# A fused eight-layer kernel: three scratch loads get another outermost dimension, and a LayerNorm moves by half a step

## The chip, the cores and the metric
The kernel runs on one core of a Trainium2 chip. The metric is the device time of one execution in microseconds. TensorE is called PE, VectorE DVE, ScalarE ACT, GpSimd POOL, and SyncE, which issues most DMAs, SP.

## The reference, cut to what matters
Eight sub-layers run one after the other on x of 4 x 512 x 128 floats. Each one normalizes x, computes, normalizes the result and adds it to x:

```python
x = x + _layernorm(_L0_attn_ref(_layernorm(x), ...))   # 16 heads of 8, T5 bias
x = x + _layernorm(_L0_ffn_ref(_layernorm(x), ...))    # two layers of local attention and gated MLP
x = x + _layernorm(_L1_attn_ref(_layernorm(x), ...))   # linear attention
x = x + _layernorm(_L1_ffn_ref(_layernorm(x), ...))    # mixture of experts
x = x + _layernorm(_L2_attn_ref(_layernorm(x), ...))   # relative positions in q, k and v
x = x + _layernorm(_L2_ffn_ref(_layernorm(x), ...))    # mixture of experts
x = x + _layernorm(_L3_attn_ref(_layernorm(x), ...))
x = x + _layernorm(_L3_ffn_ref(_layernorm(x), ...))    # butterfly MLP
```

Three of them are touched. L0 attention is `softmax(q k^T * scale + bias[h]) v`. The MLP of the L0 FFN is

```python
h = shift_token(x)
h = (h - mu) / jnp.sqrt(var + 1e-05) * lg + lb
h = h @ w1 + b1
a, g = jnp.split(h, 2, axis=-1)
x = x + (a * gelu(g)) @ w2 + b2
```

L2 attention adds, to the scores of a query i and a key j, a term of q and one of k taken from tables at `clip(j - i, -31, 31) + 31`, and adds to the output the attention weights summed by that clipped distance, times a table.

## The kernel before
One function builds each sub-layer. Engines run their own instruction streams and wait on semaphores. A DMA adds 16 to its semaphore when all has landed.

**L0 attention (`l0_attn`).** q and k are split into three bf16 parts each and stored in DRAM (`qk3`). For each head SP loads 48 rows of 2048 bf16 (4 KB) for q and 48 for k: six combinations of parts with 8 rows each. `load_parts` (line 182) does it in three DMAs (`PART_RUNS`: three, two and one combination), so six DMAs a head for q and k, and one for a band of the bias (line 304). The source pattern has the 8 rows of the head outermost and the combinations second. There are two slots, so a head's loads are issued when the head before the last is done with its scores, one head ahead of use.

**L0 FFN (`l0_ffn`).** Eight batch-layers (2 layers x 4 batches, `lb`) pass through a software pipeline of 64 steps, eight to a batch-layer. All engines walk the same steps; a table (`F_SIDE`) says in which step and which half of it PE does a side product and ACT or DVE reads it. In a step PE does: scores, side work of part 0, transposes of the step before, values of the one before that, every second step a projection (line 1230), side work of part 1. DVE does: maximum and subtraction (`mx`, line 963, `sd`, line 982), and then the rest in a fixed order. For each batch-layer, counted from its first step, statistics are taken in step 13, POOL raises the variance to the power -0.5 in step 14 (line 122), DVE normalizes in step 15 (`hn`, line 115), PE turns the result in step 15 (`hnT`, line 1163), and the g products come in step 16. POOL meanwhile does the rotary products of later batch-layers (`ct`, line 907, `st`, line 912).

**L2 attention (`l2_attn`).** 16 heads, eight steps each (`PAIRS`), two tiles of 128 x 512 scores a step. The relative terms are shifted by one column from row to row. That shift is done by DRAM: a tile is stored with rows of one pitch and loaded with rows of another (`skewed`).
- For q: `q_store(h)` writes `staged` (128 rows of 6144 bytes) to `qband`, and `q_load(h)` (line 2624) reads it back skewed into `qb`, 768 KB. POOL multiplies and adds `kb` (`combine`, lines 2716 and 2718), and DVE adds `qb` to the scores (line 2769).
- For the attention weights: `p_store` writes the bands of `pr` to `pband`, and `s_load(n)` (line 2650) reads them skewed into `sb`, 128 rows of 3072 bytes, 384 KB, twice a head. POOL masks (`cut`, line 2723), DVE turns (`st`, line 2784), PE multiplies (line 2957).

Each of these loads is four DMAs, one for each batch's 32 partitions. SP issues everything in one order written out by steps: in step 0 of a head a `p_store`, `q_load(h+1)` and `q_store(h+2)`, in step 3 an `s_load` and the next head's `qs` and `ks` (lines 2595 to 2599), in step 4 keys, in step 7 the second `s_load`.

Of the kernel before, what the change touches and what calls it, by code (L numbers as in the profile page):

```python
# [14 lines left out]
B = 4  # L15
# [7 lines left out]
HEADS, HD = 16, 8  # L23
# [152 lines left out]
def load_parts(queue, dst, parts, h, sem, is_q):  # L176

    size = parts.shape[1] * parts.shape[2]
    for first, count, q_part in PART_RUNS:
        off = (q_part if is_q else 0) * size + h * HD * parts.shape[2]  # L180
        src = bass.AP(parts.tensor, parts.offset + off, [[parts.shape[2], HD], [0 if is_q else size, count], [1, parts.shape[2]]])
        queue.dma_start(dst[first * HD:(first + count) * HD], src).then_inc(sem, 16)
# [534 lines left out]
def window_mask():  # L717
# [19 lines left out]
F_ROTATE = {-8: 0, -6: 1, -4: 2, -2: 3}  # L737
F_SUM, F_MLP_SUMS, F_MLP_POWER, F_MLP_LN, F_BIAS, F_OUT, F_FINAL_SUMS, F_FINAL = 11, 13, 14, 15, 15, 20, 21, 22
F_FIRST, F_LAST = -8, F_FINAL


def l0_ffn(nc, xs, c, w):
# [14 lines left out]
    with ExitStack() as ctx:  # L757
# [90 lines left out]
        with nc.Block() as block:  # L848
# [34 lines left out]
            def _(g):  # L883
# [5 lines left out]
                for step in steps():  # L889
                    lb = due(step, F_MLP_POWER)  # L890
                    if lb is not None:
# [34 lines left out]
            def _(v):  # L926
# [21 lines left out]
                for step in steps():  # L948
# [29 lines left out]
                    if live(step):  # L978
                        v.wait_ge(m["mx_ready"], step + 1)
                        if step >= 2:  # L980
                            v.wait_ge(m["t_ps"], step - 1)
                        v.tensor_tensor(sd[:, u, :, :, :], scored, mx[:, u, :, :].unsqueeze(3).broadcast_to([P, 2, 2, P]),
                                        ALU.subtract).then_inc(m["sd_ready"], 1)
                    lb = due(step, F_MLP_LN)
                    if lb is not None:
                        ln.normalize(v, ch, lambda t: ht[:, t, :], lambda t: hn[:, t, :])
                        ch.wait()
                        v.sem_inc(m["hn_ready"], 1)
                    lb = due(step, F_BIAS)
# [29 lines left out]
                    for offset, t in F_ROTATE.items():  # L1019
                        lb = due(step, offset + 1)  # L1020
                        if lb is not None:
                            n, k = lb * NT + t, t % 2
                            v.wait_ge(m["ct_ready"], n + 1)
                            v.wait_ge(m["st_ready"], n + 1)
                            v.tensor_tensor(st[:, k, :, :], ct[:, k, :, :], st[:, k, :, :], ALU.add).then_inc(m["sum_ready"], 1)
                    lb = due(step, F_MLP_SUMS)
                    if lb is not None:
# [1222 lines left out]
def l2_attn(nc, xs, c, w, scratch):  # L2250
# [4 lines left out]
    with ExitStack() as ctx:  # L2255
# [319 lines left out]
        with nc.Block() as block:  # L2575
            @block.sync
            def _(sp):
# [28 lines left out]

                def skewed(band, b, offset, step, width):

                    pitch = width + GRP
                    return bass.AP(band.tensor, band.offset + b * GRP * pitch + offset, [[pitch + step, GRP], [1, width]])  # L2610

                def q_store(h):
                    sp.wait_ge(m["l_ready"], ROUND["q", h, 3])
                    if h >= QBAND_RING:
                        before = h - QBAND_RING
                        sp.wait_ge(qband_read[before % 2], 16 * B * (before // 2 + 1))
                    sp.dma_start(qband[h % QBAND_RING][:, 0:ROW], staged[h % 2][:, :, :].rearrange("p a n -> p (a n)")).then_inc(q_stored[h % QBAND_RING], 16)

                def q_load(h):
                    sp.wait_ge(q_stored[h % QBAND_RING], 16 * (h // QBAND_RING + 1))  # L2620
                    if h >= 2:
                        sp.wait_ge(m["nm_ready"], PAIRS * (h - 1))
                    for b in range(B):
                        sp.dma_start(qb[h % 2][b * GRP:(b + 1) * GRP, :, :].rearrange("p a n -> p (a n)"),
                                     skewed(qband[h % QBAND_RING], b, GRP - 1, -1, ROW)).then_inc(qband_read[h % 2], 16)

                def p_store(o):
                    n, u = o // 2, 4 * (o % 2)
                    sp.wait_ge(m["p_ready"], 4 * o + 4)
                    if n >= PBAND_RING and o % 2 == 0:  # L2630
                        before = n - PBAND_RING
                        sp.wait_ge(s_read[before % 2], 16 * B * (before // 2 + 1))
                    dst = pband[n % PBAND_RING][:, GRP:].rearrange("p (a c) -> p a c", c=BAND)
# [10 lines left out]
                def s_load(n):  # L2644
                    for o in (2 * n, 2 * n + 1):
                        sp.wait_ge(p_stored[o % PR_RING], p_stores(o))
                    if n >= 2:
                        sp.wait_ge(m["st_ready"], n - 1)
                    for b in range(B):
                        sp.dma_start(sb[n % 2][b * GRP:(b + 1) * GRP, :, :].rearrange("p a n -> p (a n)"),  # L2650
                                     skewed(pband[n % PBAND_RING], b, 1, 1, HROW)).then_inc(s_read[n % 2], 16)

# [34 lines left out]
            def _(g):  # L2687
# [23 lines left out]
                def combine(h):  # L2711

                    g.wait_ge(qband_read[h % 2], 16 * B * (h // 2 + 1))
                    g.wait_ge(m["l_ready"], ROUND["k", h, KEY_ROUNDS - 1])
# [5 lines left out]
                def cut(n):  # L2720

                    g.wait_ge(s_read[n % 2], 16 * B * (n // 2 + 1))
                    g.tensor_tensor(sb[n % 2][:, :, 0:GRP], sb[n % 2][:, :, 0:GRP], inside.unsqueeze(1).broadcast_to([P, NB // 2, GRP]),
# [934 lines left out]
```

## Time and profile before

| | |
|---|---|
| three runs | 2168.96, 2169.95, 2165.56 us, median 2168.96 |
| the profiled execution | 2168.96 us, its span 2167.2 us |
| mean granted TensorE clock | 0.900 |
| PE busy | 1763.1 us (81%) |
| PE weight loads busy | 1296.3 us (60%) |
| DVE busy | 1644.3 us (76%) |
| ACT busy | 1066.7 us (49%) |
| POOL busy | 839.5 us (39%) |
| DMA | 129.45 MB in 133848 packets |

The span is the time from the first to the last instruction of the profiled execution. Busy times overlap, so they don't add up to it. The granted clock is the share of TensorE's full speed that it was given.

### The profile page before, as it was taken

The numbers are of one execution on the slowest core, as the hardware profiler recorded it, in microseconds if no ns is written. First come the engines' busy times: TensorE is split into PE (matmuls) and PEld (weight loads), VectorE is DVE, ScalarE is ACT, GpSimd is POOL, SyncE is SP. The second block draws the span as 40 slices with busy tenths as digits, with TensorE's granted clock in tenths as the row PEclk, the third lists the DMA queues.
The fourth block names the chain that finished last, engine by engine and source line by source line (L and its number), as shares of the span: only waits on it lengthen the run. The fifth ranks groups of instructions, "written<-read, shape, count | busy, mean of one in ns | idle before, by whom it ended". The sixth has DMA issues, their size and how long they took to land. (4 is left out here: it accounts for less than half of the span.)

```text
span 2167.2 us, 46455 instructions
## 1 busy us (share of the span) xinstructions
PE 1763.1 (81%) x16408; PEld 1296.3 (60%) x16408; DVE 1644.3 (76%) x3948; ACT 1066.7 (49%) x2023; POOL 839.5 (39%) x632
## 2 busy tenths in 40 slices
PE   6999974889888875599999568888877589996656
PEld 4777761555555652378888435565554378885434
DVE  6999996776777756789999857999999742225674
ACT  5888862555555421144555335666665233332632
POOL 3000006765555501134545345545554139802111
PEclk9999996999999996689999767999997779997877
DMA  4111102100000000000000185666665250000000
GB/s 122 56 56 47 47 16 76 35 19 19 18 19 19 19 1 5 13 13 26 25 25 12 18 255 149 160 175 168 154 160 129 54 207 20 19 0 7 1 1 23
DMA packets 133848, 129.45 MB, mean 60 GB/s; under 512 B 79797, under 2 KB 110363, under 8 KB 132914
## 3 DMA queue, kind: packets, MB, share of 16 engines
q1 hardware_dynamic: 132754, 126.80, 21.5%
q8 instruction: 101, 1.65, 0.3%
q10 hardware_dynamic: 928, 0.47, 0.1%
q14 instruction: 65, 0.53, 0.1%
HBM read 78.59 MB, written 40.81 MB: 55 GB/s over the span
## 5 line engine op out<-in xcount | busy, mean ns | idle before, releaser
L2848 ACT ACTIVATE l2a_pr<-l2a_ps_s,l2a_nm 128x512 f32<-128x512 f32 x256 | 174.3, 686 | 129.7 <-DVE l2a_nm L2771 129.5
L529 ACT ACTIVATE l0a_pr<-l0a_sm,l0a_nm 128x512 f32<-128x512 f32 x256 | 185.6, 726 | 43.7 <-DVE l0a_nm L398 42.3
L398 DVE CUSTOM_DVE_ANT_0 l0a_sm<-l0a_ps_s,l0a_tb 128x512 f32<-128x512 f32 x256 | 174.9, 684 | 21.6 <-PE l0a_ps_s L613 15.0
L2771 DVE TENSOR_REDUCE l2a_nm<-l2a_ps_s 128x2 f32<-128x1024 f32 x128 | 156.7, 1224 | 4.4
L2778 DVE STREAM_TRANSPOSE l2a_tt<-l2a_pr 128x1024 f32<-128x1024 f32 x128 | 157.9, 1234 | 0.6 <-ACT l2a_pr L2848 0.6
L621 PE MATMUL l0a_ps_p<-top_c_ident,l0a_pr 128*128 128x128 f32 x1024 | 155.5, 274 | 0.0
L1703 POOL TENSOR_TENSOR l1f_h<-l1f_lm,l1f_sg 128x512 f32<-128x512 f32 x72 | 93.0, 1291 | 152.0 <-DVE l1f_lm L1769 75.9
L621 PEld LDWEIGHTS l0a_ps_p<-top_c_ident,l0a_pr 128*128 128x128 f32 x1024 | 128.6, 141 | 22.0 <-issue 0.9
L2102 ACT ACTIVATE l2f_h<-l2f_ps_h 128x512 f32<-128x512 f32 x128 | 76.7, 600 | 132.1 <-PE l2f_ps_h L1615 126.1
L1831 ACT ACTIVATE l1f_csb<-l1f_ps_c,l1f_b3e 128x512 f32<-128x512 f32 x128 | 88.3, 690 | 102.8 <-PE l1f_ps_c L1615 94.0
L2069 DVE SCALAR_TENSOR_TENSOR l2f_acc<-l2f_ps_y,l2f_comb,l2f_acc 128x128 f32<-128x128 f32 x112 | 31.5, 344 | 133.6 <-PE l2f_ps_y L2143 133.6
L1143 PE MATMUL l0f_ps_side<-l0f_wqkv,l0f_hT 128*128 128x512 f32 x192 | 108.3, 655 | 15.6 <-ACT l0f_hT L1054 9.5
L2143 PEld LDWEIGHTS l2f_ps_y<-l2f_w2T,l2f_h 128*128 128x128 f32 x1024 | 119.1, 192 | 2.8
L2143 PE MATMUL l2f_ps_y<-l2f_w2T,l2f_h 128*128 128x128 f32 x1024 | 119.3, 275 | 0.0
L907 POOL TENSOR_TENSOR l0f_ct<-l0f_raw,l0f_cos_scaled 128x1024 f32<-128x1024 f32 x32 | 75.8, 2370 | 107.6 <-ACT l0f_raw L1067 81.7
L2944 PE MATMUL l2a_ps_o<-l2a_tt,l2a_vd 128*32 128x256 f32 (+7 forms) x1472 | 112.9, 350 | 0.0
L923 POOL TENSOR_TENSOR l0f_rn<-l0f_ss,top_c_half 128x16 f32<-128x16 f32 x32 | 95.0, 2970 | 43.6 <-DVE l0f_ss L1007 43.2
L613 PE MATMUL l0a_ps_s<-l0a_ks,l0a_qs 65*128 65x512 bf16 x256 | 99.5, 389 | 9.4 <-issue 7.4
L2915 PE MATMUL l2a_ps_s<-l2a_ks,l2a_qs 65*32 65x480 bf16 (+12 forms) x960 | 100.1, 315 | 0.0
L349 POOL COPY l0a_vh<-l0a_va 128x128 f32 x14 | 4.1, 294 | 243.9 <-PE l0a_ps_o L632 243.9
L2914 PE MATMUL l2a_ps_s<-l2a_ks,l2a_qs 65*32 65x128 bf16 (+13 forms) x896 | 82.2, 285 | 14.9 <-ACT l2a_pr L2848 14.7
L406 DVE COPY l0a_pT<-l0a_ps_p 128x512 f32<-128x512 f32 x128 | 87.9, 687 | 0.0
(535 smaller groups left out, 5059.0 us busy)
## 6 DMA issues: line engine op xcount, KB each, us to landing
l_qband<-l2a_staged SPq DMA_DIRECT2D x16, 768.0 KB, 5.9
l2a_qb<-l_qband SPq DMA_DIRECT2D x64, 192.0 KB, 3.7
l2a_sb<-l_pband SPq DMA_DIRECT2D x128, 96.0 KB, 2.2
l0a_tb<-l_bias SPq DMA_DIRECT2D x16, 448.0 KB
l2a_ks<-l_k SPq DMA_DIRECT2D x16, 384.0 KB
l_pband<-l2a_pr SPq DMA_DIRECT2D x32, 192.0 KB, 3.4
l_pband<-l2a_pr SPq DMA_DIRECT2D x32, 144.0 KB, 2.0
l2f_upw<-in_L_ffn_up_weights SPq DMA_DIRECT2D x9, 512.0 KB, 11.6
```

The costliest lines, as they stand in the source:

```text
L398: v.tensor_tensor_reduce(sm[j % 4][:, :], ps_s[j % 2][:, :], tb[slot][:, off:off + N][:, ::-1], -1.0, 3e38, ALU.add, ALU.min, nm[:, j % 4: ...
L529: a.activation(pr[j % 4][:, :], sm[j % 4][:, :], ACT.Exp, bias=nm[:, j % 4:j % 4 + 1], scale=-1.0).then_inc(m["p_ready"], 1)
L613: pe.matmul(ps_s[j % 2][:, :], qs[slot][:, b * N + it * P:b * N + (it + 1) * P], ks[slot][:, b * N:(b + 1) * N], start=True, stop=True).th ...
L621: last = pe.transpose(ps_p[j % 4][:, tile(k)], pr[j % 4][:, tile(k)], ident[:, :])
L923: g.tensor_tensor(rn[:, u, :], ss[:, u, :], c["half"][:, :], ALU.pow).then_inc(m["rn_ready"], 1)
L1143: last = pe.matmul(bank[:, :], hT[:, tile(t)], wqkv[:, l, i * F_INNER:(i + 1) * F_INNER], start=True, stop=True)
L2143: last = pe.matmul(ps_y[b % 2][:, t, :], h[b % 2][:, k, t * P:(t + 1) * P], w2T[slot][:, k, :], start=(k == 0), stop=(k == FC - 1))
L2771: v.tensor_reduce(nm[:, g % 2, :], ps_s[g % 2][:, :, :], AX, ALU.max, negate=True).then_inc(m["nm_ready"], 1)
L2778: v.transpose(tt[n % 2][:, u * NB:(u + 2) * NB, :].rearrange("p (u k) i -> p u (k i)", u=2), pr[g // 2 % PR_RING][:, 2 * (g % 2):2 * (g % ...
L2848: a.activation(pr[slot][:, 2 * (g % 2) + u, :], ps_s[g % 2][:, u, :], ACT.Exp, bias=nm[:, g % 2, u:u + 1], accum_out=rs[:, n % 2, 2 * (g % ...
L2915: last = pe.matmul(out[:, 0:N - right], q, keys(0, right, N), start=True, stop=True)
L2944: last = pe.matmul(ps_o[n % 2][GRP * g:GRP * (g + 1), (lo - a0) * GRP:(hi - a0) * GRP], vd[h % 2][:, v, k, :], tt[n % 2][:, block:block + ...
```

## The change
Three things are edited.
- In `load_parts` the two outer dimensions of the source change places. The rows of q and of k then lie in another order on the partitions, the same one for both, so their product is the same sum.
- In L2 attention the four DMAs of `q_load` and of `s_load` become one, whose source has the batch as its outermost dimension, then the 32 rows. The counts on which others wait change with it.
- In the L0 FFN the constant for the power is dropped and the normalize is due in step 14, late in DVE's order of that step, instead of in step 15 behind the subtraction. The power stays in step 14. `hnT` moves from part 1 to part 0 of step 15.

```diff
-        src = bass.AP(parts.tensor, parts.offset + off, [[parts.shape[2], HD], [0 if is_q else size, count], [1, parts.shape[2]]])
+        src = bass.AP(parts.tensor, parts.offset + off, [[0 if is_q else size, count], [parts.shape[2], HD], [1, parts.shape[2]]])
...
-    (12, 0, "rT", 0), (13, 0, "h", 0), (15, 1, "hnT", 0),
+    (12, 0, "rT", 0), (13, 0, "h", 0), (15, 0, "hnT", 0),
...
-F_SUM, F_MLP_SUMS, F_MLP_POWER, F_MLP_LN, F_BIAS, F_OUT, F_FINAL_SUMS, F_FINAL = 11, 13, 14, 15, 15, 20, 21, 22
+F_SUM, F_MLP_SUMS, F_MLP_LN, F_BIAS, F_OUT, F_FINAL_SUMS, F_FINAL = 11, 13, 14, 15, 20, 21, 22
...
-                    lb = due(step, F_MLP_POWER)
+                    lb = due(step, F_MLP_LN)
...
-                    lb = due(step, F_MLP_LN)
-                    if lb is not None:
-                        ln.normalize(v, ch, lambda t: ht[:, t, :], lambda t: hn[:, t, :])
-                        ch.wait()
-                        v.sem_inc(m["hn_ready"], 1)
                     lb = due(step, F_BIAS)
...
                             v.tensor_tensor(st[:, k, :, :], ct[:, k, :, :], st[:, k, :, :], ALU.add).then_inc(m["sum_ready"], 1)
+                    lb = due(step, F_MLP_LN)
+                    if lb is not None:
+                        ln.normalize(v, ch, lambda t: ht[:, t, :], lambda t: hn[:, t, :])
+                        ch.wait()
+                        v.sem_inc(m["hn_ready"], 1)
                     lb = due(step, F_MLP_SUMS)
...
-                def skewed(band, b, offset, step, width):
+                def skewed(band, offset, step, width):
 
                     pitch = width + GRP
-                    return bass.AP(band.tensor, band.offset + b * GRP * pitch + offset, [[pitch + step, GRP], [1, width]])
+                    return bass.AP(band.tensor, band.offset + offset, [[GRP * pitch, B], [pitch + step, GRP], [1, width]])
...
-                    for b in range(B):
-                        sp.dma_start(qb[h % 2][b * GRP:(b + 1) * GRP, :, :].rearrange("p a n -> p (a n)"),
-                                     skewed(qband[h % QBAND_RING], b, GRP - 1, -1, ROW)).then_inc(qband_read[h % 2], 16)
+                    src = skewed(qband[h % QBAND_RING], GRP - 1, -1, ROW)
+                    sp.dma_start(qb[h % 2][:, :, :].rearrange("p a n -> p (a n)"), src).then_inc(qband_read[h % 2], 16)
...
-                    for b in range(B):
-                        sp.dma_start(sb[n % 2][b * GRP:(b + 1) * GRP, :, :].rearrange("p a n -> p (a n)"),
-                                     skewed(pband[n % PBAND_RING], b, 1, 1, HROW)).then_inc(s_read[n % 2], 16)
+                    sp.dma_start(sb[n % 2][:, :, :].rearrange("p a n -> p (a n)"), skewed(pband[n % PBAND_RING], 1, 1, HROW)).then_inc(s_read[n % 2], 16)
...
-                    g.wait_ge(qband_read[h % 2], 16 * B * (h // 2 + 1))
+                    g.wait_ge(qband_read[h % 2], 16 * (h // 2 + 1))
...
-                    g.wait_ge(s_read[n % 2], 16 * B * (n // 2 + 1))
+                    g.wait_ge(s_read[n % 2], 16 * (n // 2 + 1))
```

## Rows read from the trace of the kernel before

**Rows 1.** Windows: the loop of L2 attention and one of its heads
```profile
core 0: us, PE busy (x) PEld busy (x) DVE busy (x) ACT busy (x) POOL busy (x), PEclk, DMA share, GB/s
...
1308.00:1705.00 397.00, 323.10 (x5155) 216.27 (x5154) 377.46 (x508) 239.53 (x645) 195.16 (x155) 0.91 0.59 151
1552.90:1576.75 23.85, 19.87 (x335) 13.76 (x332) 23.17 (x32) 15.12 (x41) 12.88 (x10) 0.96 0.61 160
```

**Rows 2.** Windows of 1 us: part loads, FFN weights, q_store; same columns
```profile
33.00:34.00 1.00, 0.00 (x0) 0.00 (x0) 0.00 (x0) 0.00 (x0) 0.00 (x0) 0.50 0.51 146
...
339.00:340.00 1.00, 0.00 (x0) 0.00 (x0) 0.96 (x8) 0.00 (x0) 0.50 (x1) 0.50 1.02 421
...
1582.00:1583.00 1.00, 1.00 (x26) 0.87 (x28) 0.97 (x3) 0.82 (x3) 0.00 (x0) 1.00 0.94 381
```

**Rows 3.** Tile l0a_qs and SP's timeline in L0 attention: start, us, what
```profile
L613 PE MATMUL l0a_ps_s<-l0a_ks,l0a_qs x256: 381/382/631, 36.7 to 303.6; 65*128 65x512 bf16 x128
...
29.40 2.12 SPq L182 DMA_DIRECT2D l0a_qs<-l_qk  x3
...
53.15 2.13 SPq L182 DMA_DIRECT2D l0a_qs<-l_qk  x3
...
69.75 2.10 SPq L182 DMA_DIRECT2D l0a_qs<-l_qk  x3
```

**Rows 4.** DMA issues: count, KB each, median us from issue to landing
```profile
l2a_qb<-l_qband SPq DMA_DIRECT2D x64, 192.0 KB, 3.7
l2a_sb<-l_pband SPq DMA_DIRECT2D x128, 96.0 KB, 2.2
```

**Rows 5.** SP's timeline in one head of L2 attention
```profile
1576.78 1.79 SPq L2624 DMA_DIRECT2D l2a_qb<-l_qband  x4
...
1586.15 0.42 SPq L2595 DMA_DIRECT2D l2a_qs<-l_q  x1
...
1589.35 0.59 SPq L2605 DMA_DIRECT2D l2a_rvt<-l_rv  x1
1594.27 0.37 SPq L2642 DMA_DIRECT2D l_pband<-l2a_pr  x1
```

**Rows 6.** Timeline of the readers: the same head, then the loop's end
```profile
1585.63 1.27 POOL L2716 TENSOR_TENSOR l2a_qb<-l2a_qb,l2a_masks 128x512 f32<-128x512 f32 x1 [8.88 <-ACT l2a_kb L2836]
...
1593.38 0.73 POOL L2723 TENSOR_TENSOR l2a_sb<-l2a_sb,l2a_masks 128x256 f32<-128x256 f32 x1
...
1599.19 0.94 DVE L2784 STREAM_TRANSPOSE l2a_st<-l2a_sb 128x768 f32<-128x768 f32 x1
...
1699.85 1.71 SPq L2650 DMA_DIRECT2D l2a_sb<-l_pband  x4
...
1703.44 0.73 POOL L2723 TENSOR_TENSOR l2a_sb<-l2a_sb,l2a_masks 128x256 f32<-128x256 f32 x1 [4.74 <-DMA l2a_sb<-l_pband]
```

**Rows 7.** Timelines of DVE, POOL and PE, steps 14 and 15 of a batch-layer
```profile
627.88 0.43 DVE L1017 TENSOR_TENSOR l0f_on<-l0f_ps_o,l0f_rr 128x256 f32<-128x256 f32 x1
...
630.21 3.17 DVE L115 TENSOR_SCALAR l0f_hn<-l0f_ht,l0f_ln_mean_var,l0f_ln_rstd 128x128 f32<-128x128 f32 x4
...
628.24 2.36 POOL L907 TENSOR_TENSOR l0f_ct<-l0f_raw,l0f_cos_scaled 128x1024 f32<-128x1024 f32 x1 [1.71 <-ACT l0f_raw L1067]
...
629.67 0.60 PE L1205 MATMUL l0f_ps_p<-top_c_ident,l0f_sd 128*128 128x128 f32 x4
...
631.81 1.02 PE L1143 MATMUL l0f_ps_side<-l0f_wqkv,l0f_hT 128*128 128x512 f32 x2
633.58 0.63 PE L1163 MATMUL l0f_ps_side<-top_c_ident,l0f_hn 128*128 128x128 f32 x4 [0.75 <-DVEq L988]
```

**Rows 8.** Tile l0f_hn, and DVE's timeline at the stage's end
```profile
L115 DVE TENSOR_SCALAR l0f_hn<-l0f_ht,l0f_ln_mean_var,l0f_ln_rstd x32: 333/346/1308, 463.7 to 809.5; 128x128 f32<-128x128 f32 x32
...
806.81 1.11 DVE L115 TENSOR_SCALAR l0f_yn<-l0f_r,l0f_last_ln_mean_var,l0f_last_ln_rstd 128x128 f32<-128x128 f32 x4 [1.12 <-POOL l0f_last_ln_rstd L122]
...
808.68 1.11 DVE L115 TENSOR_SCALAR l0f_hn<-l0f_ht,l0f_ln_mean_var,l0f_ln_rstd 128x128 f32<-128x128 f32 x4
```

More of the change, by code:

```diff
@@ L2615, in q_store @@
                         before = h - QBAND_RING
-                        sp.wait_ge(qband_read[before % 2], 16 * B * (before // 2 + 1))
+                        sp.wait_ge(qband_read[before % 2], 16 * (before // 2 + 1))
                     sp.dma_start(qband[h % QBAND_RING][:, 0:ROW], staged[h % 2][:, :, :].rearrange("p a n -> p (a n)")).then_inc(q_stored[h % QBAND_RING], 16)
@@ L2631, in p_store @@
                         before = n - PBAND_RING
-                        sp.wait_ge(s_read[before % 2], 16 * B * (before // 2 + 1))
+                        sp.wait_ge(s_read[before % 2], 16 * (before // 2 + 1))
                     dst = pband[n % PBAND_RING][:, GRP:].rearrange("p (a c) -> p a c", c=BAND)
```

## The prediction
> **What bounds the kernel now.** I read the profile's page first: the span is 2167.2 us, the profiled execution took 2168.96 us, which is also the median of the three runs, so 1.76 us lie around the span and everything below is added to 2168.96. No engine is busy throughout, so I looked at the three stages that the change touches by themselves. The longest effect can come from L2 attention, which is bound by DVE: 377 of 397 us over the loop, 23.17 of 23.85 us in one head [rows 1]. There the DMA engines are no side matter: share 0.61 over a head, at 160 GB/s. Next I read the DMA views: one-microsecond windows for how many engines a transfer uses [rows 2], the issue times on SP [rows 3, 5], the landings [rows 4], and the readers of the loads [rows 6]. For the LayerNorm I read the timelines of three engines beside each other [rows 7, 8].
>
> **The transfers, and on how many engines they run.** In the window of 33 to 34 us only the part loads of L0 attention move, whose source has 8 as its outermost size. The DMA share is 0.51 and the rate 146 GB/s [rows 2]. Loads and stores of 128 partitions reach a share of 1.02 and 0.94 and 421 and 381 GB/s [rows 2]. So a source with 8 outermost uses 8 of the 16 engines, and they are full. One engine then moves 146/(0.51 x 16) = 17.9 GB/s at the least and 421/(1.02 x 16) = 25.8 GB/s at the most. I take it that what holds for 8 holds for smaller outermost sizes, which no row shows by itself: after the change the part loads have 3 and 2 outermost (the third still 8), and the merged loads of L2 attention have B = 4. They would run on 3, 2 and 4 engines.
>
> The Trainium skill says the same and gives the way to 4: in "DMA: Bandwidth & Descriptors", section "Why a DMA increments its semaphore by 16 and not by 1", the number of engines is the largest number up to 16 that divides the slowest dimension of both sides, and the lowest-numbered engines are used. The row's factor of 8 agrees. The same page, under "Rules for kernel authors", speaks for the merge: many small transfers are to be coalesced, and two transfers to disjoint partition groups are better one transfer of 128 partitions. By that rule alone the merged loads would cost nothing, which is the third rival below.
>
> **Part 1, the part loads of L0 attention (line 182).** The loads of a head come once in some 17 us (from 53.15 to 69.75 it is 16.6), a whole head ahead of use [rows 3]. On the busiest engine the q and k parts of a head are now 2 x (8 + 8 + 1) = 34 rows of 4 KB, 139 KB, where they are 12 rows, 49 KB, now: 5.4 to 7.8 us for 1.9 to 2.7. With the bias this still fits in 17 us, so heads 2 to 15 cost nothing; their cover is the head of scores that runs meanwhile. Head 0 has no cover: its part loads issue from 29.4 us on and the first score starts at 36.7 [rows 3]. The longer transfer shows by 3.5 to 5.1 us, less what hides under the issue. I take +3 us, with 0 and +5 as ends.
>
> **Part 2, the LayerNorm of the L0 FFN.** Nothing is added or removed but order: the normalize of four tiles moves from the middle of step 15 to the end of step 14 on DVE, and PE turns it (hnT) before, not after, the transposes, values, projection and v product of that step. I followed one batch-layer [rows 7]; three more repeat it. Now DVE ends step 14 at 628.31, does the maximum and subtraction of step 15, and normalizes from 630.21 in 3.17 us, though the same four take 1.11 us where POOL rests: single ones go from 333 to 1308 ns [rows 8]. Two of them last as long as the two instructions of POOL's st, which runs then, so DVE and POOL take turns. After the change the normalize would start at 628.31, 0.07 us behind the start of ct (628.24, 2.36 us). So it ends at about 633.4 all the same, and DVE stands from 628.3 instead of from 630.2. Behind it are queued the maximum and subtraction, which run ahead of it today (between 628.31 and 630.21), so DVE is late by these. PE is worse off: hnT comes at 633.5 as before, but the transposes, values, projection and v product, which run from 629.67 to 632.83 now, wait behind it. The scores of step 16, which follow hnT today, come after all of these, and the hT copy and the q product after the scores: 3.2 us of PE work and a handover to ACT and back, +3.4 us. This alignment is there in four of the eight batch-layers; in the first DVE is 0.3 us ahead of ct, and I count about half; in the others POOL has no rotation or DVE has the final norm anyway: 4 x 3.4 + 1.5 = 15. At the end of the stage something comes back: the last normalize starts at 808.68 behind the final norm and addition of the batch before (from 806.81 on) [rows 8]; ahead of them it is ready some 2.5 us sooner, and all that follows is a chain. Some of the 15 may lie in waits that are there anyway, so I take +10 us; ends -5 and +16. The earlier g products gain nothing, as they stay in step 16.
>
> **Part 3, the skewed loads of L2 attention (lines 2624 and 2650).** A head needs one load of 768 KB and two of 384 KB, now 12 DMAs of 192 or 96 KB that land in 3.7 and 2.2 us [rows 4]. Removed are 9 issues a head of about 0.45 us [rows 5], but SP has idle stretches of several us in each head [rows 5] and DVE is the bound: gain nothing. The cost is in the four engines. The 1.57 MB are 393 KB an engine: 15.2 us a head at 25.8 GB/s, 22.0 at 17.9. The rest of the traffic goes to all 16: the mean share of 0.61 over 23.85 us is 14.6 us [rows 1], and the skewed loads are 1.57 of 3.82 MB of it (160 GB/s over the head), 6.0 us, so 8.6 us remain. The sum on engines 0 to 3 is 23.8 to 30.6 us against the head's 23.85. I take 22 GB/s, between the two: 17.9 + 8.6 = 26.5, +2.65 us for each of some 15 heads, 40 us.
>
> Is there slack that hides it? For one load, yes. A load of qb is issued at 1576.78 and the combine that reads it starts at 1585.63, set by ACT's kb; behind it on POOL come the v factors and the cut at 1593.38, and DVE needs that at 1599.19 [rows 5, 6]. So the load may land 5 us late. But once the four engines hold more than a head's time of work, the backlog grows from head to head until a wait takes it up: first the head's qs and ks (issued at 1586.15, behind two skewed loads in the same queues), then the cut. What is late next is PE at the head's first scores, then DVE, which has 0.7 us of idle time in a head now. The pr stores, which exp waits for three buffers later, have four of a head's eight steps, 12 us, and come last. At the loop's start qs and ks of head 0 lie behind q_load(0): 24 more rows of 6 KB, 147 KB, on each of the four engines, 5.7 us at the least, of which I count 2.6; at its end the last load is exposed (issued 1699.85, cut at 1703.44 [rows 6]): 98 KB an engine, 4.5 us where 25 KB take 1.1, of which 1 us of issue comes back: +2.4. Together 5. Part 3 is +45 us, with ends 0 and +110.
>
> **Sum.** 2168.96 + 3 + 10 + 45 = 2227 us.
>
> **The rivals.**
> - The four engines hold out: at 25.8 GB/s the sum is 23.8 us a head, just inside 23.85. For it speaks the rate in full windows, against it that the part loads stay at 17.9. Only the ends cost: 2168.96 + 3 + 10 + 5 = 2187.
> - They are slow: 17.9 GB/s, 30.6 us a head, 15 x 6.75 = 101: 2168.96 + 4 + 12 + 101 + 5 = 2291. The long waits of SP for stored pr would add to it. For it speaks that 17.9 is the one rate that rows show for a source with few outermost rows.
> - The merged loads and part loads still spread over 16 engines, so the change of their shape does nothing: only the FFN counts, 2168.96 + 10 = 2179. Against it stands the share of 0.5.
> - Faster: the loads stay hidden and the normalize slips in ahead of ct. It decides at 0.07 us: if DVE's step 14 ends before POOL's ct starts, the first pieces take 0.34 us each, and the 3.17 us shrink toward 1.11 in up to five batch-layers, and with 2.5 us at the end that is up to 5 x 2.06 + 2.5 = 13 us, some 11 of it likely: 2158. Against it: in all four middle batch-layers the order was the same.
>
> **How the numbers follow.** Chances: forecast 0.55, engines hold out 0.17, slow engines 0.16, spread over 16 0.05, faster 0.07. The time is that of the likeliest, 2227. The range goes from 2178, which leaves out the faster case, to 2300, which takes in the slow rate; beyond lie waits that pile up. A measurement tells 0.2%, 4.3 us, from no change. Faster by more: 0.07. Within: 0.05, from the low ends of the FFN with hidden loads. Slower: 0.88.
>
> **What the changed profile would show.** L2 attention: one DMA of 768 KB landing in 8 us or more and of 384 KB in 4 or more; stretches with a DMA share of 0.25; over 25 us from head to head; PE waiting for ks or POOL for sb and qb by DMA. L0 attention: first score near 40 us, and share near 0.15 in the part loads. L0 FFN: the normalize as long as 5 us, hnT ahead of the transposes, steps 15 and 16 longer by 3 us. I would be wrong if the merged loads land in 4 us, or if DVE still takes 23.85 us a head.

## The result and the profile after

The changed kernel takes 2233.14 us (median of four runs, 2231.03 to 2235.13), the kernel before 2169.45 us (four runs beside them, 2165.56 to 2170.36). The ratio is 1.0297, with an interval of 1.028 to 1.0315. The forecast was 2227 us.

The span grew from 2167.2 to 2229.3 us. Taken from the first to the last busy instruction of each stage in the two traces (for L0 attention the table has the two ends, for the others the length):

| stage | before, us | after, us | difference |
|---|---|---|---|
| L0 attention | 0.7 to 329.3 | 0.7 to 333.2 | +3.9 |
| L0 FFN | 499.0 | 516.4 | +17.4 |
| L2 attention | 498.9 | 541.3 | +42.4 |
| all others together | | | -1.6 |

Three stages carry it all. I go through them in that order, and then take the change apart.

**L0 attention.** The tile of the scores, and windows of 1 us in the part loads (us, busy time of PE, PEld, DVE, ACT, POOL, clock, DMA share, GB/s):
```profile
L613 PE MATMUL l0a_ps_s<-l0a_ks,l0a_qs x256: 381/382/634, 40.6 to 307.5; 65*128 65x512 bf16 x128
```
```profile
33.00:34.00 1.00, 0.00 (x0) 0.00 (x0) 0.00 (x0) 0.00 (x0) 0.00 (x0) 0.61 0.30 88
34.00:35.00 1.00, 0.00 (x0) 0.00 (x0) 0.00 (x0) 0.00 (x0) 0.00 (x0) 0.50 0.27 98
```
The first score starts at 40.6 us, 3.9 us later than before [rows 3], and the last one starts 3.9 us later as well (307.5 against 303.6). So heads 1 to 15 cost nothing. The share fell from 0.51 to about 0.3: fewer engines work at the same time [rows 2], though more than the 0.15 that was forecast.

**L0 FFN.** Step 14 and 15 of the batch-layer that answers to [rows 7]: DVE, POOL and PE of the kernel after (start, us, what, idle before it):
```profile
642.46 0.42 DVE L1012 TENSOR_TENSOR l0f_on<-l0f_ps_o,l0f_rr 128x256 f32<-128x256 f32 x1
642.80 5.12 DVE L115 TENSOR_SCALAR l0f_hn<-l0f_ht,l0f_ln_mean_var,l0f_ln_rstd 128x128 f32<-128x128 f32 x4
```
```profile
642.81 2.35 POOL L907 TENSOR_TENSOR l0f_ct<-l0f_raw,l0f_cos_scaled 128x1024 f32<-128x1024 f32 x1 [1.70 <-ACT l0f_raw L1067]
645.13 2.46 POOL L912 TENSOR_TENSOR l0f_st<-l0f_raw,l0f_sin_scaled 128x512 f32<-128x512 f32 x2
```
```profile
643.32 1.09 PE L1149 MATMUL l0f_ps_side<-top_c_ident,l0f_qk 128*128 128x128 f32 x8
648.13 1.09 PE L1163 MATMUL l0f_ps_side<-top_c_ident,l0f_hn 128*128 128x128 f32 x4 [3.72 <-DVEq L1025]
649.01 1.06 PE L1205 MATMUL l0f_ps_p<-top_c_ident,l0f_sd 128*128 128x128 f32 x4
...
652.92 0.38 PE L1187 MATMUL l0f_ps_s<-l0f_mask,l0f_identb 128*128 128x256 bf16 x2
```
Two more lines of PE from the kernel before, behind its hnT of [rows 7]:
```profile
634.05 0.38 PE L1187 MATMUL l0f_ps_s<-l0f_mask,l0f_identb 128*128 128x256 bf16 x2
...
636.96 1.10 PE L1143 MATMUL l0f_ps_side<-l0f_wqkv,l0f_hT 128*128 128x512 f32 x2 [1.35 <-ACT l0f_hT L1054]
```
The tile of hn in the kernel after, and the windows around PE's standstill:
```profile
L115 DVE TENSOR_SCALAR l0f_hn<-l0f_ht,l0f_ln_mean_var,l0f_ln_rstd x32: 333/1262/2473, 465.8 to 830.9; 128x128 f32<-128x128 f32 x32
```
```profile
583.87:642.80 58.93, 49.99 (x464) 32.96 (x468) 40.60 (x68) 29.77 (x48) 31.76 (x17) 0.97 0.07 17
644.50:648.00 3.50, 0.00 (x0) 0.00 (x0) 3.43 (x4) 0.59 (x2) 3.09 (x3) 0.94 0.00 0
648.00:649.00 1.00, 0.87 (x4) 0.90 (x5) 0.89 (x2) 0.00 (x0) 0.00 (x0) 0.50 0.00 0
649.00:650.00 1.00, 1.00 (x6) 0.67 (x4) 1.00 (x2) 0.74 (x1) 0.00 (x0) 0.50 0.00 0
650.00:651.00 1.00, 1.00 (x17) 0.94 (x16) 1.00 (x2) 0.63 (x2) 0.00 (x0) 0.50 0.00 0
```
The normalize lasts 5.12 us: its first instruction ends with POOL's ct, the next two with the two of st. PE turns qk and then stands 3.72 us before hnT, where before it stood 0.75 [rows 7]. The scores of step 16 start 5.0 us after the end of the normalize (647.92 to 652.92). In the kernel before they follow hnT at once, 0.67 us after that end (633.38 to 634.05). That is 4.3 us a batch-layer. From one normalize to the next it is 58.93 us here and 54.44 there (575.77 to 630.21). The windows show a part that the forecast had not counted: after the standstill the granted clock is 0.50, the lower of the two levels (1.2 of 2.4 GHz), for three microseconds, and four transposes take 1.06 us in place of 0.60 [rows 7].

The whole stage splits into the two parts, first before, then after:
```profile
330.60:829.60 499.00, 405.65 (x3680) 261.89 (x3680) 344.31 (x661) 235.23 (x373) 268.75 (x146) 0.94 0.10 24
```
```profile
334.50:850.90 516.40, 413.16 (x3680) 269.10 (x3680) 352.36 (x661) 234.97 (x373) 268.49 (x146) 0.92 0.10 23
```
PE's idle time grew by 9.9 us, and its waits for hn alone by 10.0 (from 14.8 in eight to 24.8 in eight); its other waits kept their size. The other 7.5 us are busy time: the same 3680 matmuls take longer, at a lower mean clock.

**L2 attention.** The windows that answer to [rows 1] and [rows 2]:
```profile
1330.00:1727.00 397.00, 317.93 (x4828) 211.06 (x4828) 349.43 (x467) 224.83 (x605) 190.65 (x143) 0.86 0.48 146
...
1586.00:1587.00 1.00, 1.00 (x18) 0.76 (x12) 1.00 (x2) 0.26 (x2) 0.00 (x0) 1.00 0.24 92
1587.00:1588.00 1.00, 0.64 (x6) 0.47 (x5) 1.00 (x2) 1.00 (x3) 0.00 (x0) 1.00 0.27 111
```
The DMA share is lower (0.48 for 0.59) and yet the DMA engines are what is waited for. In 142 of the 397 windows of 1 us the share is 0.20 or more and under 0.30, against 9 before: four of sixteen engines work. In the windows shown each moves 92/(0.24 x 16) = 24.0 to 111/(0.27 x 16) = 25.7 GB/s, near the fast end of the range and above the 17.9 of the part loads. Over all of the 142, which also hold shorter packets, the median is 21.5. DVE is no longer full: 349 of 397 us, 377 before.

SP's timeline of that head, and its readers:
```profile
1577.05 0.57 SPq L2624 DMA_DIRECT2D l2a_qb<-l_qband  x1
1577.72 1.28 SPq L2617 DMA_DIRECT2D l_qband<-l2a_staged  x1
...
1585.04 3.58 SPq L2595 DMA_DIRECT2D l2a_qs<-l_q  x1
1588.67 2.42 SPq L2596 DMA_DIRECT2D l2a_ks<-l_k  x1
1591.14 0.30 SPq L2599 DMA_DIRECT2D l2a_ks<-l_g  x1
...
1602.90 0.64 SPq L2624 DMA_DIRECT2D l2a_qb<-l_qband  x1
```
```profile
1592.67 1.27 POOL L2713 TENSOR_TENSOR l2a_qb<-l2a_qb,l2a_masks 128x512 f32<-128x512 f32 x1 [9.07 <-DMA l2a_qb<-l_qband]
...
1600.42 0.72 POOL L2720 TENSOR_TENSOR l2a_sb<-l2a_sb,l2a_masks 128x256 f32<-128x256 f32 x1
```
```profile
1601.18 0.98 DVE L2781 STREAM_TRANSPOSE l2a_st<-l2a_sb 128x768 f32<-128x768 f32 x1 [1.34 <-POOL l2a_sb L2720]
```
```profile
1600.51 0.23 PE L2907 MATMUL l2a_ps_s<-l2a_ks,l2a_qs 65*32 65x32 bf16 x4 [2.41 <-DMA l2a_ks<-l_g]
```
The load issued at 1577.05 lets the combine start 15.6 us later, where it used to start 8.9 us after the issue, on ACT's word [rows 5, 6]. The cut behind it ends at 1601.14 and DVE waits 1.34 us for it. PE's first scores wait for ks. Over the stage (line waited for: us in all, times, longest):
```profile
POOL l2a_qb L2713 <- DMA l2a_qb<-l_qband: 134.2, 14, 12.4
POOL l2a_sb L2720 <- DMA l2a_sb<-l_pband: 58.1, 18, 6.6
```
```profile
DVE l2a_st L2781 <- POOL l2a_sb L2720: 19.7, 11, 3.9
```
```profile
PE l2a_ps_s L2907 <- DMA l2a_ks<-l_g: 44.3, 14, 9.5
```
The stores share these engines. Landings in us, last column (before: 5.9 and 3.4), and SP's wait for stored pr:
```profile
l_qband<-l2a_staged SPq DMA_DIRECT2D x16, 768.0 KB, 15.8
...
l_pband<-l2a_pr SPq DMA_DIRECT2D x32, 192.0 KB, 7.6
```
```profile
SPq L2647 <- DMA l_pband<-l2a_pr: 74.8, 16, 5.8
```
An `s_load` reads what a `p_store` wrote, so SP waits for the store before it issues the load: 74.8 us in 16 waits, where the kernel before has one of 1.2. All that stands behind in SP's order, `q_load`, qs and ks among it, is issued later by that.

From the first combine to the last, 15 heads, it is 1328.34 to 1723.25, 26.33 us a head, where it was 1303.24 to 1658.80, 23.70. That makes 39.4 us. The loop's start took 4.1 us more (78.9 for 74.8) and its end 1.1 us less (67.4 for 68.5).

### The profile page after: what moved, and what is told of

The parts are those of the page before. It is cut to its first block and busy times, and to the rows that moved or that the text cites. A ratio compares the mean times of both kernels' runs of the same rounds, so it can differ in the third digit from the quotient of the medians.

```text
span 2229.3 us, 46311 instructions
## 1 busy us (share of the span) xinstructions
PE 1787.1 (80%) x16408; PEld 1312.2 (59%) x16408; DVE 1655.6 (74%) x3948; ACT 1064.4 (48%) x2023; POOL 839.8 (38%) x632
## 5 line engine op out<-in xcount | busy, mean ns | idle before, releaser
L2941 PE MATMUL l2a_ps_o<-l2a_tt,l2a_vd 128*32 128x256 f32 (+7 forms) x1472 | 117.8, 363 | 0.0
L963 DVE TENSOR_REDUCE l0f_mx<-l0f_ps_s 128x4 f32<-128x512 f32 x64 | 44.1, 690 | 62.6 <-PE l0f_ps_s L1194 60.4
## 6 DMA issues: line engine op xcount, KB each, us to landing
l2f_upw<-in_L_ffn_up_weights SPq DMA_DIRECT2D x9, 512.0 KB, 11.3
```

What stands on the lines that cost most here:

```text
L2941: last = pe.matmul(ps_o[n % 2][GRP * g:GRP * (g + 1), (lo - a0) * GRP:(hi - a0) * GRP], vd[h % 2][:, v, k, :], tt[n % 2][:, block:block + ...
```

## The experiments

Each stands on the kernel before, with the edit that is shown; experiment 9 has the merged load of qb besides. "+x us" is the ratio's distance from 1 times 2168.

**1. The part loads alone.**
```diff
-        src = bass.AP(parts.tensor, parts.offset + off, [[parts.shape[2], HD], [0 if is_q else size, count], [1, parts.shape[2]]])
+        src = bass.AP(parts.tensor, parts.offset + off, [[0 if is_q else size, count], [parts.shape[2], HD], [1, parts.shape[2]]])
```


> The kernel before with the part loads of L0 attention alone changed (combinations outermost). Theory (few engines, only head 0 exposed): L0 attention ends 3 to 5 us later, +4 us in all, and nothing from head 2 on. Rival (each head's loads are late): +1 us or more a head, +15 us. Rival (still all on 8 engines): 0.


Measured: 1.0014 (1.0005 to 1.0024), +3.0 us. The stage is 3.7 us longer and the first score starts at 40.4:
```profile
L613 PE MATMUL l0a_ps_s<-l0a_ks,l0a_qs x256: 381/382/634, 40.4 to 307.2; 65*128 65x512 bf16 x128
```
It is the start of the stage and nothing else.

**2. The LayerNorm alone, both moves.**
```diff
-    (12, 0, "rT", 0), (13, 0, "h", 0), (15, 1, "hnT", 0),
+    (12, 0, "rT", 0), (13, 0, "h", 0), (15, 0, "hnT", 0),
...
-F_SUM, F_MLP_SUMS, F_MLP_POWER, F_MLP_LN, F_BIAS, F_OUT, F_FINAL_SUMS, F_FINAL = 11, 13, 14, 15, 15, 20, 21, 22
+F_SUM, F_MLP_SUMS, F_MLP_POWER, F_MLP_LN, F_BIAS, F_OUT, F_FINAL_SUMS, F_FINAL = 11, 13, 14, 14, 15, 20, 21, 22
...
+                    lb = due(step, F_MLP_LN)
+                    if lb is not None:
+                        ln.normalize(v, ch, lambda t: ht[:, t, :], lambda t: hn[:, t, :])
...
```


> The kernel before with the LayerNorm of the L0 FFN alone moved (normalize at the end of step 14, hnT in part 0 of step 15). Theory (DVE held by POOL's ct, PE held behind DVE): +15 to +18 us, all between the start and the end of the L0 FFN. Rival (what the changed kernel lost there came from a later start or the PE clock): under +8 us.


Measured: 1.0091 (1.0078 to 1.0104), +19.7 us; the stage takes 516.3 us, +17.3. The 32 instructions of the normalize take 32.7 us in all, as in the changed kernel, and 21.5 us before.

**3. One of the two moves.** First DVE's alone: the constant and the moved lines of experiment 2, while hnT stays in part 1. Then PE's alone, with the normalize in the middle of step 15:
```diff
-    (12, 0, "rT", 0), (13, 0, "h", 0), (15, 1, "hnT", 0),
+    (12, 0, "rT", 0), (13, 0, "h", 0), (15, 0, "hnT", 0),
```


> The kernel before with the normalize alone at the end of step 14; PE still turns hn in part 1 of step 15, behind the transposes, values, projection and v product. Both moves together cost 18.4 us over the whole kernel and 17.3 us in the stage. Theory A (PE's order costs: hn comes no sooner and the four groups of PE work wait behind it): with PE's old order most of the cost is gone, +3 to +7 us, which is what DVE loses because the maximum and subtraction of step 15 start behind the normalize. Rival B (DVE's own time costs: the four instructions last 5.1 us in place of 3.2, in steps of 1.29 us like the two instructions of POOL's ct and the two of st): +12 to +18 us with either order of PE. Both expect the first normalize instruction at 2.4 us in the middle batch-layers.

> The kernel before with hnT alone moved from part 1 to part 0 of step 15; DVE normalizes in the middle of step 15 as before, in 3.2 us. Theory A (PE's order costs): hnT waits for hn until about 633.5 us in the batch-layer of 628 us, and transposes, values, projection and v product wait behind it, +10 to +18 us over the kernel. Rival B (DVE's time costs): DVE has its old order, so at most +2 to +6 us.


Measured: DVE's move 1.004 (1.0028 to 1.0053), +8.7 us, stage +8.0. PE's move 1.0135 (1.012 to 1.015), +29.3 us, stage +29.1. PE's hnT, first with DVE's move alone, then with PE's move alone:
```profile
638.50 0.63 PE L1163 MATMUL l0f_ps_side<-top_c_ident,l0f_hn 128*128 128x128 f32 x4 [0.79 <-DVEq L1025]
```
```profile
647.06 0.69 PE L1163 MATMUL l0f_ps_side<-top_c_ident,l0f_hn 128*128 128x128 f32 x4 [3.73 <-DVEq L988]
```
The stage in both, DVE's move first:
```profile
331.90:838.90 507.00, 413.98 (x3680) 267.75 (x3680) 353.37 (x661) 235.49 (x373) 269.54 (x146) 0.92 0.10 24
```
```profile
330.60:858.70 528.10, 414.64 (x3680) 270.81 (x3680) 348.47 (x661) 235.59 (x373) 270.66 (x146) 0.91 0.09 23
```
PE's order is the larger cause: the same 3.7 us standstill comes with hnT in part 0 and not without. DVE's move costs 8 us by itself; given the early hnT it takes 12 us off (29 to 17), since hn is ready sooner. Both sizes expected were too low, by 2 and by 11 us, but the order of the two is that of theory A, and rival B falls: DVE's time alone does not give 12 us. The reason that theory A gave for DVE's share, a late maximum and subtraction, is not shown: with DVE's move alone PE idles no longer than before (93.0 us for 93.4), and all 8 us are busy time of the same matmuls, 413.98 for 405.65 us, at the lower mean clock. With PE's move alone 20.1 us are idle time and 9.0 busy time. What brings the clock down where hnT hardly waits stays open.

**4. Another form for the normalize, at the old place and at the new one.**
```diff
+    def normalize_stt(self, v, chain, src, dst, n=NT):
+
+        v.wait_ge(self.rstd_ready, self.n)
+        for t in range(n):
+            chain.mark(v.scalar_tensor_tensor(out=dst(t), in0=src(t), scalar=self.mv[:, t, 0:1],
+                                              in1=self.rstd[:, t:t + 1].broadcast_to([P, D]), op0=ALU.subtract, op1=ALU.mult))
...
-                        ln.normalize(v, ch, lambda t: ht[:, t, :], lambda t: hn[:, t, :])
+                        ln.normalize_stt(v, ch, lambda t: ht[:, t, :], lambda t: hn[:, t, :])
```


> The kernel before with the same normalize written as a scalar_tensor_tensor (the reciprocal deviation broadcast as second tensor) in place of a tensor_scalar, at its old place. Theory (DVE's tensor_scalar and POOL's tensor_tensor take turns, the other form does not): each of the four takes 0.2 to 0.5 us beside POOL's st too, the normalize 0.8 to 2.0 us in place of 3.17, DVE is free 1.2 to 2.3 us sooner in five batch-layers, and the kernel takes 3 to 10 us less (0.995 to 0.999). Rival (the turns are about the access to memory as such, whatever the form): single ones still take 1.3 us, and the time is within 2 us of before.

> Both moves of the L0 FFN as in the change (normalize at the end of step 14, hnT in part 0 of step 15), with the normalize written as a scalar_tensor_tensor. It tells the order from the turns with POOL. If the whole cost of the two moves (18.4 us) comes from the turns, hn is ready some 3.5 us sooner and nothing is left of the cost: -8 to +3 us against before. If the order costs by itself, +8 to +18 us remain, though the four instructions take less than 2 us. If this form takes turns with POOL as well, the cost stays at 15 to 19 us.


Measured: at the old place 1.0006 (0.9996 to 1.0017), no change to tell; at the new one 1.0082 (1.0069 to 1.0095), +17.8 us, as with the old form. The tile in both:
```profile
L122 DVE SCALAR_TENSOR_TENSOR l0f_hn<-l0f_ht,l0f_ln_mean_var,l0f_ln_rstd x32: 338/350/1357, 465.9 to 813.7; 128x128 f32<-128x128 f32 x32
```
```profile
L122 DVE SCALAR_TENSOR_TENSOR l0f_hn<-l0f_ht,l0f_ln_mean_var,l0f_ln_rstd x32: 337/1319/2537, 461.4 to 828.8; 128x128 f32<-128x128 f32 x32
```
The theory fell: this form takes turns with POOL just the same, single ones up to 1357 and 2537 ns. Its second tensor is read from SBUF. The Trainium skill says in "SBUF — State Buffer", section "Who interferes with whom", that a DVE instruction with two SBUF inputs contends with a GpSimd instruction that reads SBUF, as one in a mode that uses both ports does, and that whoever comes first has the ports for the whole instruction; these rows agree. So the edit gave one kind of contention for another, and what the order costs without the turns stays open.

**5. hnT the other way, one place later.**
```diff
-    (12, 0, "rT", 0), (13, 0, "h", 0), (15, 1, "hnT", 0),
+    (12, 0, "rT", 0), (13, 0, "h", 0), (16, 0, "hnT", 0),
```


> The kernel before with hnT moved the other way: from part 1 of step 15 to part 0 of step 16, behind the scores of step 16. If each place that hnT stands earlier in PE's queue costs because PE stands still until hn is there (idle until DVE 14.8 us in all before, 36.6 us with hnT alone one part earlier), a later place gives some of the 14.8 us back: -4 to -12 us, and the idle time before hnT is under 5 us. Rival (the gate products that follow hnT are late in their turn, and the chain of the feed-forward behind them): within 3 us of before, or slower by up to 8.


Measured: 1.0 (0.9986 to 1.0013). PE's idle time before hnT:
```profile
  DVEq L988: 7.9, 1
```
One wait of 7.9 us is left of 14.8 us in eight, and the time is the same: the rival was right. So PE's 0.75 us before hnT were free in the kernel before; a likely reason is that 3 us later PE waits 1.35 us for ACT's hT copy anyway. Here a standstill costs only where it makes something late that is waited for.

**6. The load of qb merged, alone.** `merged` is the pattern of the change, with the batch outermost.
```diff
+                    return bass.AP(band.tensor, band.offset + offset, [[GRP * pitch, B], [pitch + step, GRP], [1, width]])
...
-                    for b in range(B):
-                        sp.dma_start(qb[h % 2][b * GRP:(b + 1) * GRP, :, :].rearrange("p a n -> p (a n)"),
-                                     skewed(qband[h % QBAND_RING], b, GRP - 1, -1, ROW)).then_inc(qband_read[h % 2], 16)
+                    src = merged(qband[h % QBAND_RING], GRP - 1, -1, ROW)
+                    sp.dma_start(qb[h % 2][:, :, :].rearrange("p a n -> p (a n)"), src).then_inc(qband_read[h % 2], 16)
```


> The kernel before with q_load alone merged (one DMA of 768 KB, B outermost; s_load stays four DMAs). Theory (engines 0 to 3 are full only when both loads are on them): their work in a head is 8.6 + 2.2 + 8.9 = some 20 us, under 23.85, so only the start of the loop shows: +2 to +6 us. Rival (each merged load delays its own reader by its longer landing): half of the 42 us or more, +20 us.


Measured: 1.0127 (1.0112 to 1.0142), +27.5 us; the stage 521.9 us, +23.0; a head 25.06 us.
```profile
POOL l2a_qb L2720 <- DMA l2a_qb<-l_qband: 167.5, 14, 16.2
```
```profile
DVE l2a_st L2788 <- POOL l2a_sb L2727: 11.5, 9, 2.6
```
The saturation alone would have left this load hidden. The combine starts 15 to 16 us after the issue in most heads, and DVE waits for the cut behind it: the load's own reader is late. PE waits for ks only 1.3 us in all, but SP waits 31.6 us in twelve for stored pr, where the kernel before has 1.2 in one.

**7. The loads of sb merged, alone**: the same edit in `s_load`.


> The kernel before with s_load alone merged (one DMA of 384 KB, B outermost; q_load stays four DMAs). Theory: 8.6 + 2.2 + 8.9 = some 20 us a head on engines 0 to 3, under 23.85; only the last load shows: +2 to +6 us. Rival (own reader delayed): about +20 us.


Measured: 1.0022 (1.0013 to 1.0031), +4.8 us; the stage +4.1. A head takes 23.71 us, as before; the loop's end 73.8 us in place of 68.5. POOL waits for sb 20 times and DVE for POOL's cut only twice (idle time before the readers of sb, by what ended it):
```profile
  DMA l2a_sb<-l_pband: 49.7, 20
  POOL l2a_sb L2726: 5.4, 2
```
Alone the two merges add 1.36 and 0.01 us to a head, together 2.63. That it takes both to fill the four engines fits this, and so does SP's wait for stored pr (31.6, 9.3 and 74.8 us); no run separates the two.

**8. The loads of sb on two engines.**
```diff
+                    return bass.AP(band.tensor, band.offset + b * GRP * pitch + offset, [[GRP * pitch, 2], [pitch + step, GRP], [1, width]])
...
+                    for b in (0, 2):
+                        sp.dma_start(sb[n % 2][b * GRP:(b + 2) * GRP, :, :].rearrange("p a n -> p (a n)"),
+                                     paired(pband[n % PBAND_RING], b, 1, 1, HROW)).then_inc(s_read[n % 2], 16)
```


> The kernel before with each load of sb as two DMAs of 64 partitions whose source has 2 outermost, in place of four of 32 partitions; nothing else. One DMA with 4 outermost cost +4.7 us. Theory (what counts is the number of engines that the outermost size of the source gives): two engines then carry all of sb, 393 KB each a head, which is 15.4 us at the 25.5 GB/s of a full engine and 22 us at 17.9 GB/s, and the other transfers' share of 8.6 + 2.2 us besides: 26.2 to 32.8 us against the head's 23.85, +36 to +135 us, DMA shares of about 0.12 in stretches. Rival (what costs is that few large DMAs replace many small ones, so that a reader waits for the whole): this is half way to one DMA, less than +4 us.


Measured: 1.0446 (1.0431 to 1.0461), +96.7 us; a head 29.30 us, inside the 26.2 to 32.8 expected. Two windows of it:
```profile
1603.00:1604.00 1.00, 0.47 (x12) 0.24 (x15) 0.73 (x3) 0.00 (x0) 0.00 (x0) 0.50 0.15 41
1604.00:1605.00 1.00, 1.00 (x14) 0.49 (x7) 0.38 (x2) 0.00 (x0) 0.48 (x1) 0.50 0.14 39
```
In 125 of 397 windows the share is between 0.10 and 0.20, and SP waits 157.4 us in thirty for stored pr. Half the merging costs twenty times what the whole merging does, so it is the outermost size and not the count or size of the DMAs. By the rule that the prediction takes from "DMA: Bandwidth & Descriptors" of the Trainium skill, section "Why a DMA increments its semaphore by 16 and not by 1", an outermost 2 means two engines, a share of 0.125; the windows agree.

**9. The combine two steps later on POOL**, behind values and cut, on top of the merged load of qb.
```diff
-                    if i == 4 and h + 1 < HEADS:
-                        combine(h + 1)
+                    if i == 6 and h + 1 < HEADS:
+                        combine(h + 1)
```


> The kernel with the load of qb alone merged (+25 us over before), and on POOL the combine of a head two steps later in its order, behind the values and the cut in place of ahead of them. The load lands some 15 us after its issue, where before its reader is released by ACT's kb 9.5 us after it. Theory A (POOL's order turns this into a stall: the cut and the key expansion stand behind the combine, and DVE and PE wait for them): values and cut no longer wait, and +2 to +12 us over before remain of the 25. Rival B (the four engines delay qs, ks and the stores of the next head by themselves): +20 to +30 us remain. Rival C: the maximum of the next head needs the combine at once, so that moving it only moves the wait: +20 us or more, and PE or DVE waits for comb_ready.


Measured: 1.0134 (1.0117 to 1.0151), +29.1 us, as much as without the move. POOL's wait for the DMA is gone but for one of 8.5 us. In its place:
```profile
POOL l2a_sm L2735 <- ACT l2a_pr L2852: 162.5, 19, 12.9
```
```profile
PE l2a_ps_l L2896 <- POOL l2a_xk L2712: 20.0, 8, 3.3
```
```profile
DVE l2a_ps_s L2773 <- POOL l2a_qb L2722: 7.4, 7, 2.6
```
The wait has moved, as rival C has it: the combine now starts 19 to 21 us after the issue, PE waits for the key expansion behind it, and DVE's next head for POOL. But +29 us lies in rival B's range as well, and this run does not exclude it. Of its marks, late ks are absent (PE waits 1.7 us for them) and late stores are there: SP waits 33.8 us for stored pr, and POOL now 30.9 us in eleven for sb, 4.7 in one without the move.

**10. The unmerged loads, issued late.**
```diff
-                    if i == 0 and h + 1 < HEADS:
-                        q_load(h + 1)
                     if i == 0 and 3 <= h + 2 < HEADS:
                         q_store(h + 2)
...
+                    if i == 4 and h + 1 < HEADS:
+                        q_load(h + 1)
```


> The kernel before with its four unmerged loads of qb issued four steps later in SP's order (with the keys of the head after next), some 11.3 us later, so that they land some 15 to 16 us behind the old time of issue: as late as the merged load lands, but with 16 engines on it. Theory A (what costs is that the load lands later than the 9.5 us at which POOL's combine could start, and POOL's queue, the cut and the key expansion behind it): about the cost of the merged load, +18 to +30 us, with POOL waiting for qb by DMA for 100 us or more. Rival B (what costs is the filling of four engines, which makes qs, ks and the stores late): under +8 us here.


Measured: 1.0435 (1.0417 to 1.0453), +94.3 us, far over the 18 to 30 expected.
```profile
POOL l2a_qb L2716 <- DMA l2a_qb<-l_qband: 248.8, 14, 19.4
```
The combine starts some 7 us behind the last issue in each head, so the transfers are quick (median landing 5.7 us), SP waits for stored pr no more than before (1.2 us), and the cost is lateness. Rival B, under +8, falls. The size missed because the issue slips too: it stands behind stores that wait for the steps of the head, and these wait for the load. In one head it comes 20.0 us behind the store of its first step (1610.62 to 1630.62), where 11.3 us had been meant. It shows that a late qb costs a head's time by itself; it does not measure how the 27 us of experiment 6 split between the landing and the share that qb takes from other transfers. That stays open.

No version beats the kernel before by more than a measurement tells.

## Why the prediction was right, and where a step missed

2227 was forecast, 2233.14 measured, 1.0297 against 1.027. The mechanisms named are all there; that the sum comes so near is in part luck: qb's late reader makes half of part 3 and PE's lower clock 7.5 us of part 2, and the forecast had nothing for either.

- **Number of engines**: right. A share of 0.24 for an outermost 4, 0.15 for an outermost 2, and a fall in the part loads, to 0.3 and not to the 0.15 forecast.
- **Rate of an engine**: 22 GB/s was taken between 17.9 and 25.8. Single windows show up to 25.7, the median over such windows is 21.5. At 25.5 the four engines hold 15.4 + 8.6 = 24.0 us of work, just over the 23.85 of a head, at 21.5 it is 18.3 + 8.6 = 26.9 us; a head takes 26.33. So the rate does not tell by itself whether the forecast or the rival of the fast engines had this term right. The rival gave 2187 because it charged nothing below a head's time, and one load merged alone, with some 20 us of work by the same sum, already costs 1.36 us a head.
- **Part 3**: +45 forecast, +42.4 in the stage; 2.63 us a head against 2.65. The size is right for a reason partly wrong. The step that failed is the slack: "For one load, yes ... So the load may land 5 us late." The bound was 5 us, but the landing was never worked out against it. Its 197 KB an engine take 7.7 us at 25.5 GB/s by themselves, it shares the engines with the store issued 0.7 us behind it, and its reader starts 15 to 16 us after the issue, some 6 to 7 us late. Merging qb alone costs 1.36 us a head, half of the whole, where this step has nothing. The other half shows in the waits that were forecast: ks late for PE (44.3 us, 1.3 with qb alone merged), cut late for DVE (19.7 us). How they become late was seen only in part: the stores of pr were to "come last", as exp has time for them, but SP itself waits for them before each load of sb, 74.8 us in all, and that and SP's long issues (below) hold back the issue of q_load, qs and ks.
- **Ends of the loop**: start +4.1 for 2.6, end -1.1 for +2.4. With sb alone merged the end did cost 5.3 us; why the changed kernel doesn't pay that, no run shows.
- **Part 2**: +10 taken, 15 counted, +17.4 measured. The mechanism held: hnT ahead of four groups of PE work, hn no sooner, and the way from the end of the normalize to the scores longer by 4.3 us where 3.4 was forecast (3.16 of work and a handover). The term that was missing is the clock: 7.5 of the 17.4 us are PE's matmuls taking longer, and the forecast had nothing for that; PE's longer waits are 10.0. "Some of the 15 may lie in waits that are there anyway" was wrong, since PE's other waits did not shrink, as was the gain of 2.5 us at the stage's end: from the last but one normalize to the last it is 25.94 us before and 26.0 after. The count of four full batch-layers was right: PE stands 3.7 us before hnT in four of the eight, 2.70 in the first. The periods from normalize to normalize grew less evenly, by 1.9, 4.2, 4.5, 5.5, 0.4, 2.9 and 0.1 us.
- **The faster rival**: DVE did come before ct, by 0.01 us in the batch-layer shown, and by 0.39 us in the first, whose two first instructions took 336 and 341 ns. The next ones then took 2379 and 1289, 4.10 us in all against 3.55 before. Being first gives two short instructions and not four.
- **Part 1**: +3 forecast, +3.9 in the stage, +3.0 by itself in the runs.
- **Saved issues**: 9 issues fewer a head gave nothing, as forecast. SP in fact got slower (below).

## What to carry to other kernels

Before several DMAs are merged into one, look at the outermost size of the merged pattern: four DMAs of 32 rows use all engines, one with 4 outermost uses four of them, and the profile shows it as windows with a share of 0.25 while everything waits. When a transfer gets longer, work out its landing against its own reader, with what is queued ahead of and beside it, before asking whether the engines hold the sum, and look which stores slow down with it and who waits for those. And when a result is to be ready sooner, check that its producer is not slowed by a neighbour; if the consumer moves and the producer doesn't, an in-order engine stands still for the difference, and on PE a lower clock can come on top (here 7.5 of 17.4 us), but the same idle time in another place can be free.

## What the hardware showed that was not expected

- An issue on SP can itself take microseconds. In the changed kernel the issue of qs (16 times) took 419/3638/8887 ns (least, median, most), before 419/420/1644, and its 384 KB of ks 2.42 us in the head shown. With only one of the loads merged the medians stay at 420 and 460 ns. It delays everything behind it in SP's order, as the g rows of ks, for which PE waits.
- PE's clock. After PE stood for 3.72 us (to 648.13) the granted clock was 0.50 from 648 to 651 us, and in the kernel before, with a stop of 0.75 us at the same place, 1.00. The Trainium skill names this in "TensorE: Matmul & The Clock Gate", section "What's actually happening": an idle array falls to 1.2 GHz, and activity releases it. The rows agree. But with DVE's move alone, where PE stands only 0.79 us before hnT, the mean clock of the stage is 0.92 as well, so this standstill is not all that brings it down. Mean clock over the kernel: 0.885, before 0.900.
- The two forms of the normalize, with one or with two tensors, lengthen alike beside POOL, in steps of 1.29 and 1.35 us.
